# Two attention layers and a mixture of experts on one core: order of PE work at the end of a step, bias splitting on GpSimd, keys before queries, and one semaphore for each of the last gathers

**Profiler page.** The page is one execution under the profiler, slowest core; times in us unless marked ns, Lnnn a source line. Parts: engine busy times, 40 slices in busy tenths (PEclk is TensorE's granted clock), DMA queues, the critical chain, the costliest instruction groups (busy, mean ns, idle before and its releaser), DMA issues.

```text
span 506.1 us, 8720 instructions
## 1 busy us (share of the span) xinstructions
PE 434.0 (86%) x3133; PEld 255.5 (50%) x3133; DVE 366.9 (72%) x1022; ACT 233.3 (46%) x440; POOL 166.1 (33%) x210
## 2 busy tenths in 40 slices
PE   3667885999999999999999999989888988889930
PEld 1433544554455645655564656546444536566620
DVE  1757688867895897788679868847985646765785
ACT  1142633385376358527643852754253331544432
POOL 6113340330242042324122431403413566061541
PEclk9979799799999999999999999999999999999985
DMA  7600000000003002100300030030071145023223
GB/s 212 215 2 1 3 2 0 3 1 1 1 4 85 2 3 52 35 2 4 85 1 4 3 84 3 3 85 1 3 219 34 41 98 172 1 84 101 73 69 99
DMA packets 19048, 23.94 MB, mean 47 GB/s; under 512 B 2454, under 2 KB 15326, under 8 KB 18110
## 3 DMA queue, kind: packets, MB, share of 16 engines
q1 hardware_dynamic: 15260, 18.27, 13.4%
q0 software_dynamic: 1648, 4.07, 2.9%
q10 hardware_dynamic: 2098, 1.05, 0.8%
HBM read 16.79 MB, written 6.28 MB: 46 GB/s over the span
## 4 chain that ended last, share of the span: by engine, by line
PE 58%; DVE 19%; ACT 4%; DMA 4%; issue 3%; POOL 2%; SPq 0%; POOLq 0%; DVEq 0%
PE ps_r L1063 8%; PE ps_r L1088 6%; PE ps_r L936 5%; PE ps_st L1027 5%; PE ps_st L1340 4%; PE ps_r L1076 4%; PE ps_r L831 3%; PE ps_r L913 3%; ACT pt L2049 3%; PE ps_r L767 2%; DVE rmax L1428 2%; PE ps_r L1360 2%; PE ps_r L1042 2%; DVE qbuf L1579 2%; DVE rmax_a L1428 2%
## 5 line engine op out<-in xcount | busy, mean ns | idle before, releaser
L648 POOL TENSOR_TENSOR qkr<-qkr,prod 128x512 f32<-128x512 f32 (+1 forms) x48 | 52.5, 1098 | 156.4 <-DVE prod L1567 156.2
L1428 DVE TENSOR_REDUCE rmax_a<-ps_r 128x2 f32<-128x512 f32 (+1 forms) x96 | 62.0, 684 | 23.4 <-PE ps_r L913 23.3
L1428 DVE TENSOR_REDUCE rmax<-ps_r 128x2 f32<-128x512 f32 (+1 forms) x96 | 62.3, 683 | 18.8 <-PE ps_r L1042 14.3
L2049 ACT ACTIVATE pt<-ps_st 128x1024 f32<-128x1024 f32 x48 | 46.9, 1019 | 26.9 <-PE ps_st L1027 26.9
L684 POOL TENSOR_TENSOR oT<-pvb,oT 128x1024 f32<-128x1024 f32 x14 | 32.9, 2372 | 70.6 <-DMA oT<-inv_dram 70.6
L2040 ACT ACTIVATE pt<-ps_st 128x1024 f32<-128x1024 f32 x48 | 46.6, 1024 | 14.6 <-PE ps_st L815 14.4
L1063 PE MATMUL ps_r<-pt,vb 128*64 128x512 f32 x192 | 48.2, 608 | 0.8 <-ACT pt L2049 0.5
L2131 ACT ACTIVATE pvb<-ps_r 128x512 f32<-128x512 f32 x32 | 19.0, 596 | 64.2 <-PE ps_r L1063 63.9
L1027 PE MATMUL ps_st<-qbuf,kbuf 64*128 64x512 f32 x288 | 39.8, 408 | 0.0
L913 PE MATMUL ps_r<-kq_a 128*128 128x512 f32 x84 | 35.5, 475 | 4.6 <-DVE bias L1635 3.7
L767 PE MATMUL ps_r<-cbt 128*128 128x256 bf16 (+1 forms) x96 | 30.7, 319 | 0.0
(11 more groups left out here) (257 smaller groups left out, 903.0 us busy)
## 6 DMA issues: line engine op xcount, KB each, us to landing
oT<-inv_dram SPq DMA_DIRECT2D x14, 512.0 KB, 5.7
xs_dram<-pvb SPq DMA_DIRECT2D x1, 2048.0 KB
pt<-in_L_ffn_w SPq DMA_DIRECT2D x2, 1024.0 KB, 7.7
ys_dram<-qkr SPq DMA_DIRECT2D x14, 128.0 KB, 1.8
qkr<-xs_dram POOLq DMA_DIRECT2D x4, 256.0 KB, 6.4
x_all<-in_L_attn_x ACTq DMA_DIRECT2D x1, 896.0 KB, 6.2
pvb<-xs_dram POOLq DMA_DIRECT2D x3, 256.0 KB, 4.5
out<-x_all SPq DMA_DIRECT2D x1, 640.0 KB, 3.9
```

The lines of the kernel that those rows point to most:

```text
L648: nc.gpsimd.tensor_tensor(part, part, prod[:, (3 * t + i) % 2, 0:w], ALU.add).then_inc(add_in, 1)
L1428: nc.vector.tensor_reduce(heads_of(i), ps_r[:, b, :].rearrange("p (h k) -> p h k", h=4 if i < 4 else 2), AX.X, ALU.max).then_inc(free[b], 1)
L2049: nc.scalar.activation(pt_b(kind)[:, 8 * half:8 * half + 8, :], ps_st[:, c % 2, :, :].rearrange("p b (h t) -> p (b h) t", h=4), ACT.Exp, s ...
```

**Old kernel.**

- median of 3 executions: 505.92 us (505.67 to 510.81)
- profiled execution, its own time: 507.95 us
- profiled execution, span: 506.1 us
- TensorE matmul busy: 434.0 us (86%), 3133 instructions
- VectorE busy: 366.9 us (72%)
- ScalarE busy: 233.3 us (46%)
- GpSimd busy: 166.1 us (33%)
- chain that ended last: PE 58%, DVE 19%, ACT 4%, DMA 4%, issue 3%, POOL 2%
- granted TensorE clock: 0.96, mean

**Task.**

```python
# first attention (B=8, T=256, C=128, HEADS=16, HD=8)
q = (x @ Wq + bq).reshape(B, T, HEADS, HD)
k = (x @ Wk + bk)[:, :, None, :]
v = (x @ Wv + bv)[:, :, None, :]
q, k = _apply_rope(q, sin, cos, HD), _apply_rope(k, sin, cos, HD)
att = softmax(where(causal, -inf, einsum('bthd,bThd->bhtT', q, k) / sqrt(HD)))
x = _layernorm(x + einsum('bhtT,bThd->bthd', att, v).reshape(B, T, C) @ Wo + bo)

# second attention (HQ=16, HKV=4, K=V=64) and experts (E=8, TOPK=2, HID=256)
h = x + _attention(_rmsnorm(x, g1), wq, wk, wv, wo)
def _moe(x, ...):                     # x = _rmsnorm(h, g2)
    logits = xf @ router_w + router_b
    vals, idx = top_k(logits, 2); scores = softmax(vals)
    # a token keeps its choice while the expert has room (cap = n / 8)
    y = gelu(xf @ w2[e] * (xf @ w1[e])) @ w3[e]     # e = the expert a token got
    slot = where(tmask > 0, y, xf)
    return einsum('tkD,tk->tD', slot, scores)
out = _layernorm(x + h + _moe(...))
```

**Modification.** Five things. (1) In the steps with both stages, `scores_a(s, 2)` goes ahead of the transposes of the second attention's third piece r02 (`turn_qk(s, 0, 2, 3)`), and `values_a(s, 1)` (ring entry av1) ahead of those of r12; ScalarE's program copies av1 before it takes r12's high parts. (2) The seven instructions that split the biases move from VectorE to GpSimd, at the end of its step -4, and TensorE waits for them only before `project_a` of step -3. (3) For batches 0 and 1 GpSimd spreads the keys before the queries, with a semaphore of their own. (4) In step -1 VectorE reduces the second attention's maxima 4 and 5 after the layer norm and the scaling that feed `xn`, not before. (5) The three last gathers get a semaphore each, and tiles 13 and 14 are added and their statistics taken ahead of tile 15.

```diff
@@ -75,7 +75,7 @@
          ("MA", "am11"), ("SB", "bv3"), ("MB", "bm8"), ("MB", "bm9"), ("MA", "nm1"), ("PB", "p02"), ("SB", "sm1"),
          ("PA", "ax"), ("MB", "bm10"), ("MB", "bm11"), ("PB", "p10"), ("PB", "p11"), ("MB", "nmT"), ("SA", "av0"),
          ("PB", "p12"), ("PB", "r00"), ("PB", "r01"), ("PA", "qkv"), ("TB", "xfT"), ("PB", "r02"), ("TB", "lg"),
-         ("PB", "r10"), ("PB", "r11"), ("PB", "r12"), ("SA", "av1"), ("PA", "qT0"), ("PA", "qT1"), ("PA", "kT")]
+         ("PB", "r10"), ("PB", "r11"), ("SA", "av1"), ("PB", "r12"), ("PA", "qT0"), ("PA", "qT1"), ("PA", "kT")]
 AHEAD = {"PA": 4, "MA": 3, "SA": 3, "TA": 2, "PB": 2, "MB": 1, "SB": 0, "TB": -1}
 FIRST = -AHEAD["PA"]
 ROUTED = [NB - 2, NB]
@@ -405,7 +405,8 @@
         xe_in = [[sem(f"xe_in{i}{k}") for k in range(len(CHUNKS_X[i]))] for i in range(2)]
         ys_dma = [sem("ys_dma0"), sem("ys_dma1")]
         yg_even_odd = [sem("yg_even"), sem("yg_odd")]
-        yg_last = [sem("yg_last0"), sem("yg_last1")]
+        yg_three = sem("yg_three")
+        yg_final = [sem("yg_final0"), sem("yg_final1"), sem("yg_final2")]
         fin_in, fin_act = sem("fin_in"), sem("fin_act")
         f_var, f_ln, f_r0, f_root = sem("f_var"), sem("f_ln"), sem("f_r0"), sem("f_root")
         inv_sb = sem("inv_sb")
@@ -431,6 +432,7 @@
         v_in = sem("v_in")
         hi_in = sem("hi_in")
         kz_in = sem("kz_in")
+        keys_in = sem("keys_in")
         blocks_zero = sem("blocks_zero")
         chain_k = sem("chain_k")
         chain_o = sem("chain_o")
@@ -621,15 +623,36 @@
                 pool.wait_ge(chain_k, n + 1)
                 both = qkr_a[:, :, 0:QA].rearrange("p t (h d) -> p t h d", d=DA)
                 high = hr[:, :, :].bitcast(F32).rearrange("p t (h d) -> p t h d", d=DA)
+                places = kz[:, :, 0:P].rearrange("p t (a r) -> p t a r", a=4)
+                one, hi_k = (x[:, :, H:, :].broadcast_to([P, NT, 4, DA]) for x in (both, high))
+
+                def spread_keys(done):
+                    for i in (0, 2):
+                        nc.gpsimd.tensor_copy(places[:, :, :, DA * i:DA * (i + 1)], hi_k)
+                    nc.gpsimd.tensor_tensor(places[:, :, :, DA:2 * DA], one, hi_k, ALU.subtract).then_inc(done, 1)
+
+                if n < 2:
+                    spread_keys(keys_in)
                 nc.gpsimd.tensor_tensor(qz[:, :, :, 2 * DA:3 * DA], both[:, :, 0:H, :], high[:, :, 0:H, :],
                                         ALU.subtract)
                 for i in range(2):
-                    nc.gpsimd.tensor_copy(qz[:, :, :, DA * i:DA * (i + 1)], high[:, :, 0:H, :])
-                places = kz[:, :, 0:P].rearrange("p t (a r) -> p t a r", a=4)
-                one, hi_k = (x[:, :, H:, :].broadcast_to([P, NT, 4, DA]) for x in (both, high))
-                for i in (0, 2):
-                    nc.gpsimd.tensor_copy(places[:, :, :, DA * i:DA * (i + 1)], hi_k)
-                nc.gpsimd.tensor_tensor(places[:, :, :, DA:2 * DA], one, hi_k, ALU.subtract).then_inc(kz_in, 1)
+                    ins = nc.gpsimd.tensor_copy(qz[:, :, :, DA * i:DA * (i + 1)], high[:, :, 0:H, :])
+                if n < 2:
+                    ins.then_inc(kz_in, 1)
+                else:
+                    spread_keys(kz_in)
+
+            def split_biases():
+
+                pool.wait_ge(first_bias, 48)
+                pool.wait_ge(late_bias, 32)
+                nc.gpsimd.tensor_copy(bias3[:, :], bias[:, :]).then_inc(bias_in, 1)
+                pool.wait_ge(bias_in, 2)
+                for k, rows in enumerate((slice(RG, 2 * RG), slice(2 * RG, P), slice(2 * RG, P))):
+                    nc.gpsimd.tensor_tensor(bias[rows, :], bias[rows, :], bias3[rows, :], ALU.subtract).then_inc(bias_in, 1)
+                    pool.wait_ge(bias_in, 2 * k + 3)
+                    nc.gpsimd.tensor_copy(bias3[rows, :], bias[rows, :]).then_inc(bias_in, 1)
+                    pool.wait_ge(bias_in, 2 * k + 4)
 
             def split_weights():
 
@@ -708,6 +731,7 @@
                     for z in range(2):
                         nc.gpsimd.memset(kdiag[z][:, :, :, :].bitcast(F32), 0.0).then_inc(zeroed, 1)
                     nc.gpsimd.memset(zeros, 0.0).then_inc(zx_in, 1)
+                    split_biases()
                 if "PB" in on:
                     pool.wait_ge(add_in, 6 * (s + 2) + 6)
                     if "SB" in on:
@@ -742,9 +766,10 @@
                 gather(k, 0, yg_even_odd[k % 2])
             for a in range(2):
                 pool.wait_ge(ys_dma[a], 16 * ((NG + 1 - a) // 2))
-            for part in range(2):
-                for k in range(*GATHERS[2 + part]):
-                    gather(k, 1, yg_last[part])
+            for k in range(*GATHERS[2]):
+                gather(k, 1, yg_three)
+            for i, k in enumerate(range(*GATHERS[3])):
+                gather(k, 1, yg_final[i])
 
 
         @block.tensor
@@ -889,7 +914,10 @@
 
             def turn_keys_a(s):
 
-                pe.wait_ge(kz_in, s + AHEAD["PA"] + 1)
+                if s < FIRST + 2:
+                    pe.wait_ge(keys_in, s + AHEAD["PA"] + 1)
+                else:
+                    pe.wait_ge(kz_in, s + AHEAD["PA"] + 1)
                 o = fill(s, "kT")
                 for i, t in enumerate((0, 0, 1)):
                     mm = nc.tensor.transpose(o[:, P * i:P * (i + 1)], kz[:, t, 0:P], ident)
@@ -1109,11 +1137,11 @@
                 pe.wait_ge(x_in, 16)
                 pe.wait_ge(c_in, C_IN)
                 pe.wait_ge(wo_in, 16)
-                pe.wait_ge(bias_in, BIAS_OPS)
                 form_maxima_a(s, 0, 8)
                 turn_maxima_a(s, 0)
                 turn_input_a(s)
                 form_maxima_a(s, 8, 12)
+                pe.wait_ge(bias_in, BIAS_OPS)
                 project_a(s)
                 turn_maxima_a(s, 1)
                 scores_a(s, 0)
@@ -1291,16 +1319,18 @@
                     project_a(s)
                 if "TB" in on:
                     turn_tokens(s)
+                if "SA" in on:
+                    scores_a(s, 2)
                 if "PB" in on:
                     turn_qk(s, 0, 2, 3)
-                if "SA" in on:
-                    scores_a(s, 2)
                 if "TB" in on:
                     logits(s)
                 if "PB" in on:
-                    turn_qk(s, 1, 0, 3)
+                    turn_qk(s, 1, 0, 2)
                 if "SA" in on:
                     values_a(s, 1)
+                if "PB" in on:
+                    turn_qk(s, 1, 2, 3)
                 if "PA" in on:
                     turn_queries_a(s)
                     turn_keys_a(s)
@@ -1623,21 +1653,8 @@
                                                          g1b[:, :], ALU.mult, ALU.mult)
                 ins.then_inc(xn_in, 1)
 
-            def split_biases():
-
-                dve.wait_ge(first_bias, 48)
-                dve.wait_ge(late_bias, 32)
-                nc.vector.tensor_copy(bias3[:, :], bias[:, :]).then_inc(bias_in, 1)
-                dve.wait_ge(bias_in, 2)
-                for k, rows in enumerate((slice(RG, 2 * RG), slice(2 * RG, P), slice(2 * RG, P))):
-                    nc.vector.tensor_tensor(bias[rows, :], bias[rows, :], bias3[rows, :], ALU.subtract).then_inc(bias_in, 1)
-                    dve.wait_ge(bias_in, 2 * k + 3)
-                    nc.vector.tensor_copy(bias3[rows, :], bias[rows, :]).then_inc(bias_in, 1)
-                    dve.wait_ge(bias_in, 2 * k + 4)
-
             def second_step(s):
 
-                split_biases()
                 maxima_a(s, 0, 12)
                 rotate_a(s)
                 first_keys_a(s)
@@ -1702,12 +1719,15 @@
                 own_maxima_a(s, 3, 4)
                 if "TA" in on:
                     residual_a(s)
-                maxima(s, 2, 6)
+                early = s == FIRST + 3
+                maxima(s, 2, 4 if early else 6)
                 own_maxima_a(s, 4, 6)
                 if "TA" in on:
                     layernorm_a(s)
                 if "PB" in on:
                     normed(n, x1_all[:, NT * n:NT * (n + 1), :])
+                if early:
+                    maxima(s, 4, 6)
                 own_maxima_a(s, 6, 7)
                 if "TB" in on:
                     residual(s, m)
@@ -1925,7 +1945,7 @@
                     for a in range(2):
                         dve.wait_ge(yg_even_odd[a], 16 * ((hi + 1 - a) // 2))
                 else:
-                    dve.wait_ge(yg_last[part - 2], 16 * (hi - lo))
+                    dve.wait_ge(yg_three, 16 * (hi - lo))
                 for k in range(lo, hi):
                     ins = V.scalar_tensor_tensor(z_all[:, k, :], yg[i][:, k - PASSES[i][0], :], wy[:, k:k + 1],
                                                  z_all[:, k, :], ALU.mult, ALU.add)
@@ -1934,6 +1954,18 @@
             def statistics(part):
 
                 for k in range(*GATHERS[part]):
+                    ins = V.bn_stats(fstat[:, k, :], z_all[:, k, :])
+                link(ins)
+
```

(17 more changed lines are left out.)

**Predicted.** TensorE was taken to bound the steady steps, with engines waiting for each other in the opening. Terms: -3.3 - 0.9 - 0.8 - 1.0 + 2.4 = -3.6 us, giving 502.3 us, range 498.8 to 505.8.

**Effect.** The kernel now needs 2.0% more time.

| | before | changed |
|---|---|---|
| median, us | 506.06 (4 executions, 505.67 to 510.81) | 518.82 (4 executions, 516.23 to 519.72) |
| ratio | | 1.0198, 95% interval 1.0155 to 1.0241 |
| span of the profiled execution, us | 506.1 | 516.2 |
| granted TensorE clock, mean | 0.96 | 0.952 |

The changed kernel is about 2% slower; 502.3 us was forecast. The medians divided give 1.025. The ratio in the table is the estimate used from here on; the two sets of four executions spread over 5.1 and 3.5 us, so the size of the loss is less certain than its sign. The page of the changed kernel: span; TensorE's busy time in all and in slices; the granted clock in slices; and three groups, the second values (L856), the exponentials of the first attention that they wait for (L2072) and the reciprocal, transfer and division (L707) that feed the output projection.

What follows compares the result with a forecast made beforehand.

Steps and rivals of the forecast that it cites:

- The opening: First row maxima, at 19.13 us: with biases on GpSimd and queries turned sooner, start near 15.4; 3.3 us gained of 3.7.
- the earlier scaled input of step -1: Step -1: the scaled input comes some 0.8 us sooner, counted as 0.8 us gained.
- The end: Last gathers: two of three adds and two of the statistics move under the last gather, about 0.9 us gained.
- Steps 1 to 3: Later exponentials and r12's bank delay next transposes to near 198.6: up to 1.5 us a step, 0.8 counted, +2.4 us.
- Steps -1 and 0: Steps without router logits: the values no longer wait for the split of r02, 0.5 us gained each.
- the strongest way to the other side: 1.5 us in full in four steps (+6.0), opening's gain lost to row transfers, 2.7 us of gain left: about 509 us.

**Why the prediction was wrong.**

**The main cause.** The new order of the repeated steps makes the kernel slower. The third scores (L840) are made before the transposes of r02, but ScalarE still takes r02's high parts first, so the exponentials of these scores start later and TensorE waits for them ahead of the second values: 9.8 us in six steps, where it stood still for 2.8 us ahead of all these matmuls before. And the transposes of r12, now behind the values, are emptied late, so that the next step's first transposes wait 0.7 us for their bank. With the order undone and all else kept, the kernel took 0.9923 of the time of the kernel before, with it 1.0198: a difference of 2.75%, or 13.9 us, with about 3 us to either side (each ratio is to the kernel before on the same chip). Put alone into the kernel before, the order made it 17.2 us slower (526.89 by 509.70); in the profiles 12.6 us of that lie in the steps it touches, and some 6.5 us behind them, at a lower granted clock that no run here explains.

In the profiles, between the transposes of the second attention's row maxima in steps -1 and 5 (one in each step, a milestone in what follows), the scores ahead of r02 alone cost 3.9 us, the values ahead of r12 alone 6.1 us, and both 14.9 us. Of these, 5.0 us are the second values of three steps running at the lower TensorE clock behind the longer wait. At full clock both cost 9.9 us, in the changed kernel as in the kernel before with the order alone.

**The opening: right, and well sized.** It was said that the first row maxima, held up by the bias instructions until 19.13 us, would start near 15.4 and 3.3 us be gained; they started at 15.86, 3.3 us earlier, and within 0.02 us of that in all five other kernels with this part of the change. With the earlier scaled input of step -1, counted at 0.8 us, and a somewhat higher granted clock up to there (0.91 for 0.84 in the stretch ahead of it), the lead at step -1's milestone was 5.7 us, more than the 4.1 us counted. What the input gave and what the clock gave was not separated; in the other profiles with this part that milestone lies between 91.7 and 93.3 us, in the two without it at 97.3 and 98.5. With the order undone, the rest of the change was worth 3.9 us by the ratio (2.0 to 5.8), where 5.0 had been counted for it.

**The end: right in this profile, with some luck.** 0.9 us was forecast for tiles 13 and 14 ahead of tile 15; the stretch from the last expert to the end shrank from 25.6 to 24.7 us. From the start of the last gather to the end it is 10.8 us in both profiles without this part of the change, and 9.9, 9.9, 10.1, 10.5, 11.1 and 11.1 us in the six with it. In the two longest tile 14's data landed so late that its add stood 1.2 us behind the DMA, and tile 15 had to follow.

**Steps 1 to 3: the mechanism was right, the size cut in half without ground.** Late exponentials behind r02's high parts (192.28 us for 191.89) and the bank of r12 that holds up the next step's first transposes (198.54 forecast as "near 198.6") are both in the trace as described. The estimate of up to 1.5 us a step was then cut to 0.8 because "some slack will take part". TensorE had been busy for 44.95 of 45.40 us in such a step: there was no slack, and each step became 1.7 us longer, step 3 another 1.6 us by the lower clock. The row that says so could have been read before.

**Steps -1 and 0: wrong sign.** A gain of 0.5 us each was counted, because the values no longer wait for the split of r02 (1.04 us before, in both steps). That wait did go, but the values also need the last exponential, and that comes later by the same change: in step -1 the third scores' exponentials ran until 100.84 us, while TensorE stood still for 2.04 us. The intervals up to the next milestones grew by 3.6 and 1.9 us. A wait for two things was judged by one of them.

**Step 4 was left out.** It has no new queries to turn, but it has the scores, the values and r12, and nothing was counted for it. The interval behind its milestone grew by 2.6 us, 1.7 of it lower clock. VectorE's reciprocal of the sums stands behind r12's split in both kernels; it now started 13.6 us behind the milestone (342.42), not 9.7 (331.96). Behind it came the transfers and GpSimd's division, and these got onto the chain that ended last: the output projection of step 5 started at 356.55 us, released by the division, and at 347.50 before, directly behind the scores. From the chain of the kernel before, and from the chain and the timeline of the changed one:

```profile
347.50 3.81 PE ps_r L936 x32
```

```profile
351.69 4.73 POOL oT L707 x2
```

```profile
356.55 3.70 PE L964 MATMUL ps_r<-wob,oT 128*128 128x128 f32 x31 [0.37 <-POOL oT L707]
```

**The clock was not in the sum.** At full clock the second values take 1.92 us, behind the longer waits 3.5 to 3.6 us in three of six steps. With the wait filled by idle matmuls in steps -1 and 4 they took 1.92 us in both, while step 1, left as it was, now took 3.61 us. Over all eight profiles these values took over 3 us in 8 of the 22 cases behind a wait of 1.4 us or more, and in none behind a shorter one. So the falls go with the waits, which the order made; why one wait is followed by a fall and the next is not stays open. The Trainium skill tells of a kernel whose short pauses between groups of matmuls, as it cycled through PSUM banks, were frequent enough to make the clock swing between its two levels, on the page "TensorE: Matmul & The Clock Gate", section "A second HAM failure mode: psum-queue depth-cycling". These traces agree that short pauses can do it (1.4 to 2.0 us here), and show it for single waits, one in a step of some 47 us.

**Summed up** (spans of the profiled executions, changed less before): -5.7 us up to step -1's milestone, +14.7 from there to step 5's, +2.9 in the interval up to step 6's, -1.8 in the rest, +10.1 in all; the forecast had -4.1, +1.4 (a loss of 2.4 less a gain of 1.0), 0 and -0.9. The full 1.5 us a step was told as the strongest way to the other side; it was what the steps' own rows gave, the measured 1.7 us lay above it, and the range stopped at 505.8.

**What stays open.** The interval up to step 6's milestone took 27.4 us at full clock in the profile of the kernel before, and 28.6 to 31.3 us in all seven other profiles, the one with the order undone and the one with the order alone among them; it has no first attention's scores or values. Only one profile of the kernel before is there, so whether it has that loss too in some of its executions is not shown.

**What to carry to other kernels.**

When TensorE is busy for 99% of a step, every wait that an edit puts into it counts in full, in every step. Before moving work ahead in one engine's order, follow it through the fixed orders of the engines that empty its buffers: here the scores were made earlier and their exponentials ran later, as ScalarE still took another piece first, and each entry of a ring that changes its place changes which bank its successors wait for. An instruction that waits for two things moves with the later one. A gain of under 1 us that hangs on when a DMA lands is not shown by one profile: here it was there in some and gone in others.

**What the runs showed of the hardware.**

- A wait of TensorE costs twice when the clock falls behind it. In step -1 it was busy for 0.96 of 3.00 us, the clock over the next 4 us was 0.57, and 1.92 us of matmuls took 3.58. With nine idle matmuls (2.11 us) in the gap the clock stayed at 1.00 in that execution.
- Two edits that cost 3.9 and 6.1 us each cost 14.9 us together. Neither alone brought the clock down in its profile; at full clock the two cost 9.9 us.
- The clock's falls are not the same from one step or execution to the next: waits of 1.4 us before the values were followed by values of 1.92 us in some steps and of 3.4 to 3.6 us in others, and waits of 2.04 us by 1.92 us in step 0 of three profiles and by 3.1 and 3.6 us in step -1 of two. The kernel with the order undone ranged from 501.57 to 509.74 us over ten executions.
